# A sequential scan on one core: the square of the sigmoid is computed by ScalarE instead of VectorE

### What is the reference?

```python
def _L3_xattn_ref(X, W_init):
    lr = 1.0 / X.shape[-1]
    def step(W, x_t):
        pre = jnp.einsum('boi,bi->bo', W, x_t)
        y_t = jax.nn.sigmoid(pre)
        dW = jnp.einsum('bo,bi->boi', y_t, x_t) - (y_t ** 2)[..., None] * W
        W_new = W + lr * dW
        return (W_new, y_t)
    _, m_traj = lax.scan(step, W_init, jnp.swapaxes(X, 0, 1))
    return jnp.swapaxes(m_traj, 0, 1)
x = x + jnp.tanh(g_xattn[3]) * _L3_xattn_ref(_layernorm(x, axis=-1), ctx_1024)
```

### What was edited?

ScalarE computes `(y/16)² = lr y²` right behind the sigmoid into a ring of two, `squared_y`, and signals it by a new semaphore. `decayed` forms (1 - square) x source on VectorE where it formed (1 + nq) x source. VectorE's `square` is gone; the first product of a token now waits for the sigmoid itself, and the first decay for the square.

```diff
+    ROOT_LR = 1.0 / 16
...
-        nq = st.sb("nq", [P, 2, C])
+        squared_y = st.sb("squared_y", [P, 2, C])
...
                 nc.scalar.activation(y_all[:, :, :, t], by_batch(v[:, :, t]), ACT.Sigmoid).then_inc(y_ready, 1)
+                if t < S - 1:
+                    act.wait_ge(y_ready, t + 1)
+                    nc.scalar.activation(by_batch(squared_y[:, t % 2, :]), y_all[:, :, :, t], ACT.Square, scale=ROOT_LR
+                                         ).then_inc(square_ready, 1)
...
                 return nc.vector.scalar_tensor_tensor(
-                    out, nq[:, t % 2, :].unsqueeze(2).broadcast_to([P, C, n]), 1.0, src, ALU.add, ALU.mult)
-
-            nq_done, summed = {}, [0]
-
-            def square(t):
-
-                yt = y_all[:, :, :, t]
-                dve.wait_ge(y_ready, t + 1)
-                nq_done[t] = step(nc.vector.scalar_tensor_tensor(by_batch(nq[:, t % 2, :]), yt, -LR, yt,
-                                                                 ALU.mult, ALU.mult))
+                    out, squared_y[:, t % 2, :].unsqueeze(2).broadcast_to([P, C, n]), 1.0, src, ALU.subtract, ALU.mult,
+                    reverse0=True)
+
+            summed = [0]
...
                                                         ALU.mult))
-                square(t + 1)
                 dve.wait_ge(own, far_done)
...
+                dve.wait_ge(y_ready, t + 1)
                 step(product(add[:, :, 0:old], t, i + 1, i + 1 + old))
-                dve.wait_ge(own, max(nq_done[t], summed[0]))
+                dve.wait_ge(square_ready, t + 1)
+                if summed[0]:
+                    dve.wait_ge(own, summed[0])
                 left_done = step(decayed(lft[:, :, 0:first], t, v[:, :, t + 1:t + 1 + first], first))
...
-                    step(nc.vector.tensor_tensor(v[:, :, cols], add[:, :, first:old], lft[:, :, first:old], ALU.add))
-                if t + 1 < S - 1:
-                    square(t + 1)
+                    summed[0] = step(nc.vector.tensor_tensor(v[:, :, cols], add[:, :, first:old], lft[:, :, first:old],
+                                                             ALU.add))
...
-            square(0)
```

More of the change, by code:

```diff
@@ L2940, in scan_steps @@
     PASSES, BEGIN = 28, 20
+    ROOT_LR = 1.0 / 16
+    assert ROOT_LR * ROOT_LR == LR
     QUARTER = (0, 1, 0, 1, 2, 3, 0, 1, 0, 1, 2, 3, 0, 1, 2, 3)
@@ L2966, in scan_steps @@
         z_ps, zT_ready, acc_ready = (st.sem(n) for n in ("z_ps", "zT_ready", "acc_ready"))
-        own = st.sem("own")
+        own, square_ready = st.sem("own"), st.sem("square_ready")
         block = ctx.enter_context(nc.Block())
```

### What does the profiler show before the change?

How to read it: one execution, slowest core, us unless ns; L and a number is a source line. 1 busy time by engine, 2 the same in 40 slices (tenths; PEclk the granted TensorE clock), 3 DMA queues, 4 the chain that set the end, 5 groups by cost and what they waited for, 6 DMA issues and landing times. The chain is left out here.

```text
span 1986.9 us, 39008 instructions
## 1 busy us (share of the span) xinstructions
PE 1834.9 (92%) x13655; PEld 1503.8 (76%) x13656; DVE 1274.7 (64%) x4643; ACT 820.8 (41%) x2233; POOL 278.0 (14%) x514
## 2 busy tenths in 40 slices
PE   8899998999998999999999998997982989999987
PEld 6567765777777998999999997775542877778854
DVE  7868876888885461221221255676797539999988
ACT  3433334666663111111111112774586434445568
POOL 2001112000001250000000054331000320001022
PEclk9999998999999999999999998998996989999999
DMA  6211112121112812223322122111000031111100
GB/s 234 91 56 43 48 48 85 44 85 44 44 44 62 286 56 82 88 87 89 89 85 89 26 59 59 46 47 53 13 0 0 1 108 36 37 39 40 25 12 32
DMA packets 142595, 124.98 MB, mean 63 GB/s; under 512 B 76896, under 2 KB 121704, under 8 KB 140648
## 3 DMA queue, kind: packets, MB, share of 16 engines
q1 hardware_dynamic: 131576, 107.65, 17.1%
q0 software_dynamic: 3072, 8.39, 1.3%
q10 hardware_dynamic: 7792, 6.95, 1.0%
HBM read 86.39 MB, written 36.63 MB: 62 GB/s over the span
## 5 line engine op out<-in xcount | busy, mean ns | idle before, releaser
L1785 ACT ACTIVATE me_sg<-me_ps_g 128x512 f32<-128x512 f32 x106 | 63.3, 597 | 484.5 <-PE me_ps_g L1650 484.5
L1825 DVE TENSOR_TENSOR me_h<-me_sg,me_ps_u 128x512 f32<-128x512 f32 x106 | 72.8, 687 | 272.9 <-PE me_ps_u L1650 272.8
L1293 ACT ACTIVATE ca_e<-ca_scored,ca_neg_max 128x256 f32<-128x256 f32 x256 | 126.5, 496 | 71.6 <-DVE ca_neg_max L1357 71.6
L1650 PE MATMUL me_ps_g<-me_x_turned,me_w 128*128 128x128 f32 x1184 | 144.7, 276 | 2.7 <-DVE me_x_turned L1845 2.7
L1650 PEld LDWEIGHTS me_ps_g<-me_x_turned,me_w 128*128 128x128 f32 x1184 | 140.6, 192 | 6.0 <-issue 4.4
L1650 PE MATMUL me_ps_u<-me_x_turned,me_w 128*128 128x128 f32 x1184 | 144.3, 275 | 0.0
L1650 PEld LDWEIGHTS me_ps_u<-me_x_turned,me_w 128*128 128x128 f32 x1184 | 138.2, 192 | 0.0
L1658 PE MATMUL me_ps_y<-me_w,me_h 128*128 128x256 f32 x592 | 133.9, 379 | 0.0
L3022 ACT ACTIVATE sc_y_all<-ss_v 128x16 f32<-128x16 f32 x256 | 60.9, 238 | 143.1 <-DVE ss_v L3119 100.9
L1658 PEld LDWEIGHTS me_ps_y<-me_w,me_h 128*128 128x128 f32 x592 | 109.7, 190 | 13.3
L1357 DVE CUSTOM_DVE_ANT_0 ca_scored<-ca_main,ca_mask_add 128x256 f32<-128x256 f32 x256 | 91.4, 421 | 21.7 <-PE ca_main L1236 21.6
(11 more groups left out here) (464 smaller groups left out, 4339.4 us busy)
## 6 DMA issues: line engine op xcount, KB each, us to landing
me_w<-in_L_ffn_w_e SPq DMA_DIRECT2D x24, 1024.0 KB, 8.2
ca_k_list<-kv_out SPq DMA_DIRECT2D x28, 256.0 KB, 2.3
ca_v_list<-kv_out SPq DMA_DIRECT2D x28, 256.0 KB, 2.3
sk_gb<-scan_g_band SPq DMA_DIRECT2D x14, 512.0 KB, 3.7
moe_x_list<-me_zeros SPq DMA_DIRECT2D x1, 5248.0 KB, 21.0
me_x_tile<-moe_x_list SPq DMA_DIRECT2D x152, 32.0 KB, 2.2
moe_y_list<-me_y ACTq DMA_DIRECT2D x37, 128.0 KB, 1.7
ca_kT<-ca_k_list SPq DMA_DIRECT2D x4, 1024.0 KB, 5.1
```

Of the source, the lines that this page charges most:

```text
L1293: nc.scalar.activation(e[:, g % 4, e_, it, :], scored[:, g % 2, e_, it, :], ACT.Exp, scale=-1.0, bias=neg_max[:, g % 2, n:n + 1], accum_ou ...
L1650: last = nc.tensor.matmul(ps[:, j * P:(j + 1) * P], w[:, n, kt, f:f + P], x[:, kt, :], start=(kt == 0), stop=(kt == KD - 1))
L1785: nc.scalar.activation(sg[:, c, :], ps_g[c][:, :], ACT.Silu).then_inc(done, 1)
L1825: nc.vector.tensor_tensor(h[:, c, :, :].rearrange("p j n -> p (j n)"), sg[:, c, :], ps_u[c][:, :], ALU.mult).then_inc(done[c], 1)
```

### What were the times without the change?

| | before |
|---|---|
| median of 3 runs, us | 1989.94 (1989.52 to 1990.51) |
| the profiled execution: its own time / its span, us | 1988.63 / 1986.9 |
| VectorE busy over the span | 1274.7 us, 64% |
| ScalarE busy over the span | 820.8 us, 41% |
| VectorE busy in the scan, 1626 to 1899 us | 131.28 us of 136 and 133.62 us of 137 |
| ScalarE busy in the same two stretches | 56.73 us and 67.96 us |

### What was predicted before the run?

The scan was taken as bound by its loop of latencies, about 273 us for 256 tokens. A gain of 2 x 64 x 0.02 = 2.6 us, rounded down to 2, gave 1988.0 us, range 1980.5 to 1996.5.

### What happened to the run time?

New time over old: 1.0025, so close to no change.

| | before | after |
|---|---|---|
| median, us | 1989.97 (1987.83 to 1992.87, 20 runs) | 1994.92 (1992.35 to 1998.12, 20 runs) |
| profiled execution: own time / span, us | 1988.63 / 1986.9 | 1992.71 / 1991.0 |
| scan in the profile, first to last sigmoid of `y_all`, us | 1625.82 to 1899.12 = 273.30 | 1625.60 to 1903.32 = 277.72 |
| VectorE busy / instructions, whole kernel | 1274.7 us / 4643 | 1273.7 us / 4388 |
| ScalarE busy / instructions, whole kernel | 820.8 us / 2233 | 879.2 us / 2488 |

The ratio is 1.0025 with a 95% interval of 1.0018 to 1.0032: the kernel became 5 us slower. The scan alone is 4.42 us longer in the profile and starts at the same point within 0.2 us, so the loss lies there. The 255 squares are gone from VectorE, and ScalarE has 255 operations more.

A forecast was written before the change was run, and what follows sets the result against it.

The forecast's parts named there:

- a loop of latencies: In the scan, each token waits for the one before, 1.00 us a token; the square's latency stays on that path.
- From sigmoid to decay: Sigmoid's end to decayed product: 0.28 to 0.30 us instead of 0.31, in two tokens per group, 2 x 64 x 0.02 = 2.6 us less.
- The hop within ScalarE: ScalarE's wait for its own sigmoid before the Square, taken to cost 0.03 us.
- the strongest way to slower: ScalarE's wait for its own sigmoid costs 0.06 us: 192 x 0.03 = 5.8 us lost, about 1996; slower over 0.2%: 0.24.
- No table load: On ScalarE in the scan, Squares among the sigmoids were expected to cause none, as the eight already there cause none.
- the sum of the older part: At the decay of the older half, this sum bounds the start and nq ran in its shadow; nothing gained there.
- their readers' slack: Spare time of the readers of az and zT, which should absorb ScalarE's sigmoid and copy starting some 0.15 us later.

### Why was the prediction wrong in its direction?

The prediction was 1988.0 us, 2 us faster, in a range of 1980.5 to 1996.5. Measured were 1994.92 us against 1989.97, ratio 1.0025 (1.0018 to 1.0032): 5 us slower, inside the range and on the other side. Slower by over 0.2% had been given the lowest chance, 0.24.

**Main cause.** The change gave the first decay of every token two semaphores to wait for, the square's and VectorE's own sum, where it had one. In the last token of each group of four the square had long been there and the sum was the one to wait for, and with the second wait in front of it the decay moved from 0.134 to 0.186 us behind the product before it (means of 62 groups), on the path to the next token. With only that second wait taken out of the changed kernel, the Square still on ScalarE, the scan was 3.81 us shorter and the kernel's ratio to the one before fell from 1.0025 to 1.0006 (0.9997 to 1.0015). With only such a wait, on a value long reached, added to the kernel before, the scan was 3.47 us longer and the ratio 1.0024 (1.0015 to 1.0033).

**Lesser cause.** ScalarE's Square, second sigmoid (for `az`) and copy of `zT` now stand ahead of the third token's sigmoid, so that the copy is still running when the sigmoid's input is ready. The sigmoid starts 0.109 us behind its input instead of 0.066 (means of 62 groups). It is late only where the copy writes partitions from 32, 64 or 96 up: there it starts 0.02 us after the copy's end, 0.10 us behind its input, in 43 of 46 groups. In the 16 groups where the copy writes the partitions from 0 up it starts 0.034 us behind its input, in 13 of them before the copy has ended. No run moved the copy to other partitions, so why they matter stays open. With the second sigmoid moved ahead of the Square the scan was 1.39 us shorter; with a Square nobody reads added to the kernel before it was 1.31 us longer; each is read from one profile.

**What remains.** With the extra wait taken out and the second sigmoid moved, both together, the changed kernel came back to 0.9995 (0.9986 to 1.0004) of the one before, its scan 5.14 us shorter than after the change and 0.72 us shorter than before it: 5.14 us of costs less 0.72 us of gain are the 4.42 us by which the scan grew.

Point by point:

- *The scan is bound by a loop of latencies, and moving the square takes its latency off VectorE but not off the loop.* Right. VectorE lost 255 operations and little came of it: with both new costs removed, the kernel was level with the one before. (The prediction's 4.2 us for four tokens is one place; the mean of 62 groups is 4.295.) The Trainium skill, "VectorE: DVE Perf Modes", section "Rules for kernel authors", advises for chained operations: "Minimize op *count*, not sems". Here the measurement decides the other way: 255 operations fewer were worth 0.7 us of the scan, and 63 further waits on a semaphore already satisfied cost 3.5 us.
- *From sigmoid to decay 0.01 to 0.03 us less, in the second and third token, 2.6 us in all.* The step is right, the sum was too large. From the sigmoid's start the decay begins at 0.533 us in place of 0.552 in the second, at 0.531 in place of 0.564 in the third, at 0.525 in place of 0.529 in the first. But from the decay to the sum that writes v it is 0.226 in place of 0.216 us in the second and 0.243 in place of 0.231 in the third, so a third to a half of it is lost again. Of 2.6 us, 0.72 were left with both new costs removed.
- *The hop within ScalarE takes 0.03 us.* Right: the Square starts 0.265 us behind the start of a sigmoid of 0.232 us. So the strongest way to slower, a hop of 0.06 us, named a time near the measured one (1996 us) for a reason that did not occur. Its sum was off too: by the prediction's own 0.28 to 0.30 us, a hop longer by 0.03 gives 0.31 to 0.33 us against 0.31 before, a loss of 0 to 0.02 a token and not of 0.03, so at most 192 x 0.02 = 3.8 us.
- *No table load.* Right: the list of ScalarE's groups over the scan has none.
- *At the sum of the older part nothing is gained, since nq ran in its shadow.* This is the term that failed. Nothing was gained, but the term was not zero: the decay that waits for this sum got its second wait there, and the last token grew from 1.275 to 1.340 us, 0.065 x 62 = 4.0 us. The sum of the prediction counted operations and hops and left out the waits in front of an instruction, which the diff shows.
- *The sigmoid for az and the copy of zT start 0.15 us later, and their readers' slack absorbs it.* Missed: in the second token they start 0.27 and 0.23 us later, and what suffered was not a reader but the next operation on the same engine. In one group the copy ended at 1763.71 us when the third token's v was ready at 1763.64; before, ScalarE had idled 0.24 us at that place. The Trainium skill, "Perfetto Trace Analysis", section "Tensor Engine Instruction (MATMUL, LD_WEIGHTS)", says that ScalarE and VectorE take their instructions strictly in order; the trace agrees, as in none of the 62 groups does the third token's sigmoid start before the copy ahead of it.

Of the last token's 0.065 us, 0.052 lie between product and decay. Another 0.016 us lie between the decay and the sum that writes v (0.285 in place of 0.269). They too come and go with the second wait: 0.281 us with the wait alone added to the kernel before, 0.270 with it taken out of the changed one. Why they do stays open.

### What carries over to other kernels?

On a path of short dependent operations, count semaphores as well as operations: if an edit gives a critical instruction a second wait, look where nothing hides it, and let an earlier instruction of the same engine take it (here the product waits for the square, which implies the sigmoid). An operation moved to an idle engine must also leave that engine free by the time its next critical input arrives, so put what depends on nothing new into the gap in which the moved operation waits. Look at the partitions as well: here the critical sigmoid was late only behind copies that write partitions from 32, 64 or 96 up. A delay at one token is partly paid back at the next, so price such an edit over the whole period, not at its own place.

### What did the runs show of the hardware?

- A second semaphore wait in front of a VectorE instruction costs about 0.05 us of start time even if its value was reached long ago (0.134 to 0.186 us from product to decay, mean of 62, in two kernels, and back to 0.136 us without it). A single wait of this kind costs nothing visible: the product in front starts 0.143 us behind the sum before it, with one wait or none. Nor does a second one where the other wait ends late: with both waits, the decay of the second token started 0.03 us behind the Square's end (1762.95 + 0.23 to 1763.21). How the engine handles the second wait the runs don't show.
- A ScalarE operation behind which the next one starts at once is slightly longer: the sigmoid took 0.238 us with the second sigmoid 0.13 us behind it, and 0.232 us where the Square's wait stood between them.
- A ScalarE sigmoid on partitions from 0 up started 0.02 us after the end of the operation in front of it where that one, a 32-partition copy, wrote partitions from 32, 64 or 96 up (43 of 46 groups, the input ready 0.08 us before the copy's end). Behind a copy to the partitions from 0 up it started 0.034 us behind its input, in 13 of 16 groups 0.03 to 0.04 us before the copy's end.
